# DMA transposes in place of TensorE transposes in a fused layer's second projection, and null-key scores taken for seven heads at once

**Profiler page.** One profiled execution on the slowest core, in us unless ns is written; L12 is line 12 of the kernel. 1 busy time (PEld: TensorE's weight loads), 2 busy tenths in 40 slices (PEclk: granted clock), 3 DMA queues, 4 the chain that ended last, 5 costly groups with the idle time before them and its releaser, 6 DMA issues. The chain is left out here.

```text
span 630.0 us, 15781 instructions; the slowest of 8 cores (624.2 to 630.0 us)
## 1 busy us (share of the span) xinstructions
PE 530.6 (84%) x6254; PEld 326.7 (52%) x6254; DVE 466.8 (74%) x869; ACT 420.0 (67%) x823; POOL 292.8 (46%) x381
## 2 busy tenths in 40 slices
PE   3258998999899877878876999998868899999976
PEld 2112232232233333454443988986437789889844
DVE  4597899998999014765996789876995588896365
ACT  2502788787878852545763788888874488889542
POOL 4120454554455530613761565654780255655163
PEclk9655899998999988797895899999997999999968
DMA  4485101000000009204363000002165000000600
GB/s 115 153 143 165 42 7 37 3 2 2 2 3 7 2 1 295 106 2 79 59 115 71 2 3 4 4 4 52 27 114 104 3 3 4 4 4 4 240 28 18
DMA packets 28282, 32.02 MB, mean 51 GB/s; under 512 B 6317, under 2 KB 23863, under 8 KB 27455
## 3 DMA queue, kind: packets, MB, share of 16 engines
q1 hardware_dynamic: 28209, 31.01, 20.0%
HBM read 21.63 MB, written 1.84 MB: 37 GB/s over the span
## 5 line engine op out<-in xcount | busy, mean ns | idle before, releaser
L912 ACT ACTIVATE aa_prob<-aa_psS 128x512 f32<-128x512 f32 x256 | 139.9, 598 | 56.6 <-PE aa_psS L1027 55.0
L930 DVE TENSOR_REDUCE aa_mx<-aa_psM 128x2 f32<-128x1024 f32 x128 | 148.5, 1220 | 17.2 <-PE aa_psM L1034 16.3
L1728 ACT ACTIVATE tb_hi<-b_psS 128x512 f16<-128x512 f32 x144 | 88.1, 612 | 34.5 <-PE b_psS L1620 30.2
L1783 POOL TENSOR_TENSOR tb_lo<-tb_full,tb_hi 128x512 f16<-128x512 f32 x64 | 73.9, 1156 | 72.9 <-ACT tb_full L1728 72.2
L1300 DVE TENSOR_REDUCE tb_nm<-b_psM 128x1 f32<-128x512 f32 (+7 forms) x128 | 92.0, 753 | 18.3 <-PE b_psM L1272 11.8
L1034 PE MATMUL aa_psM<-aa_k,aa_q 48*128 48x512 bf16 x256 | 77.7, 433 | 23.8 <-DVE aa_mx L930 12.2
L1619 PE MATMUL b_psS<-tb_qa,tb_ka 128*128 128x128 f16 x576 | 89.9, 223 | 2.4 <-DMA tb_qb<-tb_turned 0.5
L870 POOL TENSOR_TENSOR aa_prob<-aa_prob,aa_near 128x256 f32<-128x256 f32 x64 | 46.8, 731 | 93.4 <-ACT aa_prob L912 93.2
L1620 PE MATMUL b_psS<-tb_qb,tb_kb 94*128 94x128 f16 x576 | 89.7, 223 | 0.0
L1728 ACT ACTIVATE tb_full<-b_psS 128x512 f32<-128x512 f32 x144 | 88.2, 613 | 0.0
L1027 PE MATMUL aa_psS<-aa_q,aa_k 51*128 51x512 bf16 x256 | 81.9, 398 | 3.9 <-DMA aa_q<-aa_mT 3.9
(11 more groups left out here) (253 smaller groups left out, 1079.1 us busy)
## 6 DMA issues: line engine op xcount, KB each, us to landing
tw<-in_tw_dram SPq DMA_DIRECT2D x2, 2048.0 KB, 12.9
perm<-in_perm_dram SPq DMA_DIRECT2D x1, 2048.0 KB, 10.7
tb_kb<-tb_ka SPq DMA_DIRECT2D x8, 256.0 KB, 4.7
tb_ka<-tb_ka SPq DMA_DIRECT2D x8, 256.0 KB, 4.3
tb_qa<-in_tw_dram SPq DMA_DIRECT2D x1, 2048.0 KB, 10.1
tb_ka<-in_tw_dram SPq DMA_DIRECT2D x1, 2048.0 KB, 16.2
parts<-pa_parts SPq DMA_DIRECT2D x6, 256.0 KB, 2.6
tb_qb<-tb_qa SPq DMA_DIRECT2D x6, 256.0 KB, 3.5
```

What stands on the lines that cost most here:

```text
L912: nc.scalar.activation(prob[:, kb % 4, h, half * 512:half * 512 + 512], psS[(at * 4 + 2 * half + h) % 3][:], ACT.Exp).then_inc(exp_done, 1)
L930: v.tensor_reduce(mx[:, tile % 2, :, tile // 2], psM[which][:].rearrange("p (h q) -> p h q", h=2), AX.X, ALU.max, negate=True).then_inc(us ...
L1728: a.activation(to[:, r, :], psS[(par + u) % 2][:], ACT.Exp).then_inc(s["exp_done"], 1)
L1783: p.tensor_tensor(lo[:, r, :], full[:, r, :], hi[:, r, :], ALU.subtract).then_inc(s["lo_pool"], 1)
```

**Starting point.**

| what | value |
|---|---|
| device time, median of three runs | 631.39 us |
| the profiled execution: its time / span of its slowest core | 631.94 us / 630.0 us |
| busy share of the span: TensorE, VectorE, ScalarE, GpSimd | 84%, 74%, 67%, 46% |
| DMA moved in all / mean | 32.02 MB / 51 GB/s |
| `tb_kb<-tb_ka`, x8, 256 KB each | 4.7 us to landing |
| `tb_ka<-tb_ka`, x8, 256 KB each | 4.3 us to landing |
| `tb_qb<-tb_qa`, x6, 256 KB each | 3.5 us to landing |
| `tb_kc<-tb_ka`, x6, 256 KB each | 3.6 us to landing |

**Computes.**

```python
xn = layernorm(x) * norm_g + norm_b
q = l2norm(heads(xn @ Wq)) * q_scale
k, v = heads(x @ Wk), heads(x @ Wv)
k = concat([null_k, k]); v = concat([null_v, v])        # two null keys a head
sim = (q @ (l2norm(k) * k_scale).T) * 8 + slopes * -abs(j - i)
out = softmax(causal(sim)) @ v
x = x + merge(out) @ Wout
```

**Patch.** The TensorE transposes of the parts, their PSUM tile and the copies out of it are gone. The sync engine issues two DMA transposes for each tile, from the parts straight to `ka` and `qa`; the parts are kept in rings of three tiles instead of two, and each tile's transposes are issued once those of two tiles before have landed. ScalarE now writes the high part of k as a copy of the normalized k, where VectorE computed it a second time from PSUM. The projection's order on TensorE is projections only, then the first three maximum blocks.

In the heads, only head 0 takes its null scores with its last maximum block. Those of heads 1 to 7 are computed in one additional use of a PSUM buffer, ahead of the first turn, and kept in SBUF for all eight heads.

```diff
...
 NULL_COL = 512
+def use(n, k):
+    return n * USES + k + (n > 0 or k == USES - 1)
...
+def null_scores_b(nc, t, hf, heads, out):
+    for n in heads:
+        for q in range(NT):
+            cols = out[:, n, q * NNULL:(q + 1) * NNULL]
+            nc.tensor.matmul(cols, t["qa"][0:P, n, q * P:q * P + P], t["null_a"][:, hf * HALF + n, :], start=True, stop=False)
+            ins = nc.tensor.matmul(cols, t["qb"][0:B_M, n, q * P:q * P + P], t["null_b"][:, hf * HALF + n, :],
+                                   start=False, stop=True)
+    return ins
+def null_scores_at(t, buffer, col):
+    return t[f"psM{buffer}"][:, col:col + HALF * NT * NNULL].rearrange("p (h w) -> p h w", h=HALF)
+def other_null_scores_b(nc, t, pe, hf):
+    s = t["sems_b"][hf]
+    pe.wait_ge(s["use_done"], NULLS - 1)
+    null_scores_b(nc, t, hf, range(1, HALF), null_scores_at(t, NULLS % 2, 0)).then_inc(s["use_ready"], 1)
+def take_other_nulls_b(nc, t, dve, hf):
+    v, s = nc.vector, t["sems_b"][hf]
+    dve.wait_ge(s["use_ready"], NULLS + 1)
+    take_nulls_b(nc, t, slice(1, HALF), null_scores_at(t, NULLS % 2, 0)).then_inc(s["use_done"], 1)
+def take_nulls_b(nc, t, heads, scores):
+    v = nc.vector
+    scores = scores[:, heads, :]
+    v.tensor_reduce(t["nmax"][:, heads, :], scores.rearrange("p h (t n) -> p h t n", n=NNULL), AX.X, ALU.max, negate=True)
+    return v.tensor_copy(t["null"][:, heads].rearrange("p h t n -> p h (t n)"), scores)
 def max_scores_b(nc, t, pe, hf, n, k):
-    m, s, M = nc.tensor, t["sems_b"][hf], t[f"psM{(n + k) % 2}"]
+    m, s, M = nc.tensor, t["sems_b"][hf], t[f"psM{use(n, k) % 2}"]
     def row(x, rows, n, a, b):
         return t[x][0:rows, n, a:b]
@@ -1248,10 +1290,10 @@
         pe.wait_ge(s["rows"], 16 * (2 if hf else 3))
         pe.wait_ge(s["q_normed"], NT)
     if n == 0 and k == 1:
-        pe.wait_ge(s["k_hi"], NT)
-    if n * USES + k >= 2:
-        pe.wait_ge(s["use_done"], n * USES + k - 1)
+        pe.wait_ge(s["k_normed"], NT)
+    if use(n, k) >= 2:
+        pe.wait_ge(s["use_done"], use(n, k) - 1)
     if k == USES - 1:
         pe.wait_ge(s["null_parts"], n + 1)
@@ -1270,21 +1312,16 @@
             ins = m.matmul(M[:, col + a:col + z], row("qb", B_M, n, q * P, q * P + P),
                            row("kc", B_M, n, a, z), start=True, stop=(z < end))
         ins = m.matmul(M[:, col + q * P:col + end], t["identb"][:], t["upper"][:], start=False, stop=True)
-    if k == USES - 2:
-        for q in range(NT):
-            out = M[:, NULL_COL + q * NNULL:NULL_COL + (q + 1) * NNULL]
-            m.matmul(out, row("qa", P, n, q * P, q * P + P),
-                     t["null_a"][:, hf * HALF + n, :], start=True, stop=False)
-            ins = m.matmul(out, row("qb", B_M, n, q * P, q * P + P),
-                           t["null_b"][:, hf * HALF + n, :], start=False, stop=True)
+    if n == 0 and k == USES - 2:
+        ins = null_scores_b(nc, t, hf, (0,), null_scores_at(t, k % 2, NULL_COL))
     ins.then_inc(s["use_ready"], 1)
 def take_max_b(nc, t, dve, hf, n, k):
-    v, s, M = nc.vector, t["sems_b"][hf], t[f"psM{(n + k) % 2}"]
-    nm, nmax, null, turned = (t[x] for x in ("nm", "nmax", "null", "turned"))
-    dve.wait_ge(s["use_ready"], n * USES + k + 1)
+    v, s, M = nc.vector, t["sems_b"][hf], t[f"psM{use(n, k) % 2}"]
+    nm, turned = t["nm"], t["turned"]
+    dve.wait_ge(s["use_ready"], use(n, k) + 1)
     if k == USES - 1:
         if n > 0:
@@ -1298,15 +1335,19 @@
     last = k == USES - 2
     for q, col in (MAX_TILES if n else FIRST_TILES)[k]:
         ins = v.tensor_reduce(nm[:, q:q + 1], M[:, col:col + (q + 1) * P], AX.X, ALU.max, negate=True)
+    if n == 0 and last:
+        ins = take_nulls_b(nc, t, slice(0, 1), null_scores_at(t, k % 2, NULL_COL))
+    ins.then_inc(s["use_done"], 1)
     if not last:
-        ins.then_inc(s["use_done"], 1)
         return
-    ns = M[:, NULL_COL:NULL_COL + NT * NNULL].rearrange("p (t n) -> p t n", n=NNULL)
-    v.tensor_reduce(nmax[:], ns, AX.X, ALU.max, negate=True).then_inc(s["nm_chain"], 1)
-    v.tensor_copy(null[:], ns).then_inc(s["use_done"], 1)
-    dve.wait_ge(s["nm_chain"], n + 1)
-    dve.wait_ge(s["use_done"], n * USES + k + 1)
-    v.tensor_tensor(nm[:], nm[:], nmax[:], ALU.min).then_inc(s["nm_ready"], 1)
+    dve.wait_ge(s["use_done"], use(n, k) + 1)
+    v.tensor_tensor(nm[:], nm[:], t["nmax"][:, n, :], ALU.min).then_inc(s["nm_ready"], 1)
+def wait_turned(engine, s, name, tiles):
+    for k in tiles:
+        engine.wait_ge(s[f"{name}_done{k % 2}"], 16 * (k // 2) + 16)
...
-    psX = [t[n][:].bitcast(F16).rearrange("p (h e) -> p h e", e=P) for n in ("psS0", "psS1")]
...
+        def turn(k):
+            cols = slice(k * P, (k + 1) * P)
+            if k >= 2:
+                wait_turned(sp, s, "ka", (k - 2,))
+                wait_turned(sp, s, "qa", (k - 2,))
+            sp.wait_ge(s["k_lo"], k + 1)
+            sp.dma_start_transpose(t["ka"][:, :, cols], k_rows[:, k % 3, :]).then_inc(s[f"ka_done{k % 2}"], 16)
+            sp.wait_ge(s["q_lo"], k + 1)
+            sp.dma_start_transpose(t["qa"][:, :, cols], q_rows[:, k % 3, :]).then_inc(s[f"qa_done{k % 2}"], 16)
+        def move(i):
+            cols = slice(i * 2 * P, (i + 1) * 2 * P)
+            wait_turned(sp, s, "ka", (2 * i, 2 * i + 1))
+            if i < NT // 2 - 1:
+                sp.dma_start(t["kc"][0:DB, :, cols], t["ka"][0:DB, :, cols]).then_inc(s[f"rows{i}"], 16)
+            sp.dma_start(t["kb"][0:DB, :, cols], t["ka"][DB:P, :, cols]).then_inc(s["k_lo_moved"], 16)
+            if i < NT // 2 - 1:
+                wait_turned(sp, s, "qa", (2 * i, 2 * i + 1))
+                sp.dma_start(t["qb"][0:DB, :, cols], t["qa"][0:DB, :, cols]).then_inc(s[f"rows{i}"], 16)
         def double(i):
             cols = slice(i * 2 * P, (i + 1) * 2 * P)
             sp.wait_ge(s["k_lo_moved"], 16 * i + 16)
             sp.dma_start(t["ka"][DB:P, :, cols], t["ka"][0:DB, :, cols]).then_inc(s["k_hi_doubled"], 16)
-        for i in range(NT // 2):
-            cols = slice(i * 2 * P, (i + 1) * 2 * P)
-            if i < NT // 2 - 1:
-                sp.wait_ge(s["qa_done"], 2 * i + 2)
-                sp.dma_start(t["qb"][0:DB, :, cols], t["qa"][0:DB, :, cols]).then_inc(s[f"rows{i}"], 16)
-            if i > 0:
-                double(i - 1)
-            sp.wait_ge(s["ka_done"], 2 * i + 2)
-            if i < NT // 2 - 1:
-                sp.dma_start(t["kc"][0:DB, :, cols], t["ka"][0:DB, :, cols]).then_inc(s[f"rows{i}"], 16)
-            sp.dma_start(t["kb"][0:DB, :, cols], t["ka"][DB:P, :, cols]).then_inc(s["k_lo_moved"], 16)
+        for k in range(NT):
+            turn(k)
+            if k >= 2 and k % 2 == 0:
+                move(k // 2 - 1)
+            if k >= 3 and k % 2:
+                double(k // 2 - 1)
+        move(NT // 2 - 1)
         double(NT // 2 - 1)
     @block.tensor
     def _(pe):
-        m = nc.tensor
-        def turn(k, j):
-            pe.wait_ge(s[("q_lo", "k_lo")[j]], k + 1)
-            if k > 0:
-                pe.wait_ge(s[("qa_done", "ka_done")[j]], k)
-            for n in range(HALF):
-                src = (qp, kp)[j][:, k % 2, n, :, :].rearrange("p s e -> p (s e)")
-                ins = m.transpose(psX[j][:, n, :], src, t["identh"][:])
-            ins.then_inc(s[("qa_turned", "ka_turned")[j]], 1)
-        for j in range(2 if hf else 0, 3):
-            project_tile(nc, t, pe, hf, 0, j)
-        for i in range(NT + 1):
+        for i in range(NT):
             for j in range(3):
-                if i >= 2 and j < 2:
-                    turn(i - 2, j)
-                if i + 1 < NT:
-                    project_tile(nc, t, pe, hf, i + 1, j)
-        max_scores_b(nc, t, pe, hf, 0, 0)
-        turn(NT - 1, 1)
-        turn(NT - 1, 0)
-        max_scores_b(nc, t, pe, hf, 0, 1)
-        max_scores_b(nc, t, pe, hf, 0, 2)
+                if i or not hf or j == 2:
+                    project_tile(nc, t, pe, hf, i, j)
+        for k in range(3):
+            max_scores_b(nc, t, pe, hf, 0, k)
     @block.scalar
     def _(act):
         a = nc.scalar
-        def take_turned(k, j):
-            n = ("qa", "ka")[j]
-            act.wait_ge(s[n + "_turned"], k + 1)
-            a.activation(t[n][:, :, k * P:(k + 1) * P], psX[j][:], ACT.Copy).then_inc(s[n + "_done"], 1)
...
+        def split(k):
+            for source, to, ready, moved, name in ((kn, kp, "k_normed", "ka", "k_hi"), (qc, qp, "q_scaled", "qa", "q_hi")):
+                act.wait_ge(s[ready], k + 1)
+                if k >= 3:
+                    wait_turned(act, s, moved, (k - 3,))
+                a.activation(to[:, k % 3, :, 0, :], source[:, k % 2], ACT.Copy).then_inc(s[name], 1)
+        for i in range(NT):
+            for j, name in enumerate(("q_sq", "k_sq")):
+                act.wait_ge(s["proj"], i * 3 + j + 1)
+                if i >= 2:
+                    act.wait_ge(s["summed"], (i - 2) * 2 + j + 1)
```

(111 more changed lines are left out.)

**Outcome.** Run time went up by 1.9%.

The kernel takes 644.86 us, the median of four runs (642.11 to 645.97), where the kernel before takes 631.86 us beside it; the ratio is 1.0194 (95% interval 1.0167 to 1.0222). The change makes the kernel 13 us slower. Some executions of such a kernel are slower, with a lower granted clock on one die or on both; ratios here compare the fast ones.

The account below looks back on a forecast made before the run. The prediction took the DMA queue to replace VectorE as what bounds the second projection. From 631 us it added 12 us for late transposes and took off 5 us for null scores: 638 us, range 617 to 680.

Parts of the forecast that it names:

- The DMA queue takes the pace from VectorE, at 1.6 us for each 256 KB: Second projection: 30 transfers of 256 KB a half take 49 us on DMA, more than the eight tiles' 36 us.
- The last tile lands 8 to 10 us later: End of each half's projection: the last transposes, behind about 25 other transfers, land some 8 to 10 us later than PSUM copies.
- About 4 us of that are hidden behind earlier maxima, so that 6 us a half are lost: Each half: earlier tiles' maxima run meanwhile and hide part; 6 us lost, net of what VectorE gives back.
- the 12 us forecast: Both halves together: 6 us a half lost to late transposes, net of VectorE's gain, 12 us in all.
- VectorE gives back 0.6 us a tile: Second projection: VectorE sheds 1.03 us a tile, GpSimd stands next; about 0.6 us gained, 5 us a half, 10 in all.
- Taking the null scores of seven heads at once is worth 5 us: Heads: some 7.4 us of TensorE work moves ahead of the first turn, where TensorE waited; 5 us gained in two halves.

**Why the kernel became slower, and where the prediction was off.**

The main cause is that 16 transposes of 256 KB and 14 moves of 256 KB share one set of DMA engines in each half, and together they are slower than the engines that they relieve. The pace of a tile went from some 4.5 us, set by VectorE, to 5.75 us from the fourth tile on, set by the DMA engines, while VectorE and GpSimd got down to 3.46 us and then stood idle. A stage below is a half's projection with its first row maxima, up to the first scores. With the moves left out of the second half, the last query rows were ready 39.4 us after the stage's start; with them 52.8 us; with TensorE's transposes and the moves 41.8 us. The price can be estimated: without the moves, at a DMA share of 0.79, a tile's two transposes pass in 3.46 us, so one takes 0.79 x 3.46 / 2 = 1.37 us of all 16 engines; with the moves two tiles take 11.5 us at a share of about 1, and less four transposes that leaves 6.0 us for four moves, 1.5 us each. That it is bytes (or packets) and not the number of issues was shown from both sides: with the moves cut to an eighth of their bytes the pace was 4.55 us with as many issues, and with each move issued as two halves it was 5.6 us with more.

Point by point:

- *The DMA queue takes the pace from VectorE, at 1.6 us for each 256 KB.* This held: the estimates above, 1.37 us for a transpose and 1.5 us for a move, are near it, and on one core the first half's 30 transfers were issued from 299.80 to 344.65 us, in 44.9 us, where 49 us had been forecast for them. The Trainium skill, "Advanced Engine Details and Errata", section "X-Bar Transpose (TRN2)", says that transpose DMAs are as fast as regular ones. The traces agree, by these estimates: 1.37 against 1.5 us for the same 256 KB, the latter in pieces of 512 bytes.
- *The last tile lands 8 to 10 us later.* This held too: with the transposes by DMA alone, the null scores left in each head, the last query rows came 8.2 and 9.8 us later in the two halves.
- *About 4 us of that are hidden behind earlier maxima, so that 6 us a half are lost.* This step was too kind. With the transposes alone the stages grew by 6.8 and 8.9 us, 15.7 us in all against the 12 us forecast; only 1.4 and 0.9 us were hidden. The earlier maxima did not run meanwhile, because their own rows come through the same queue: in the whole change TensorE waited 21.3 us in two waits for moved query rows in the first half, 11.5 us at the longest.
- *VectorE gives back 0.6 us a tile.* Mis-sized, and without weight: the engines' pace fell by 1.0 us a tile, to 3.46 us, where GpSimd is busy for 4.00 of 4 us; nothing of it is seen in the time, since the rows wait for DMA.
- *Taking the null scores of seven heads at once is worth 5 us.* Mis-sized: undoing it in the changed kernel cost 2.4 us, and put alone into the kernel before it took 2.6 us off the median span of a core at its usual clock (624.6 against 627.2 us). The forecast added up the busy times of small matmuls that overlap, and took 7.4 us for seven heads. The heads of each half became only about 3 us shorter, and that is what the 112 matmuls take where they stand now, ahead of the turn (the transposed row maxima, on which the first scores wait): they follow each other every 0.03 us, as the timeline after shows:

```profile
504.50 0.17 PE L1249 MATMUL b_psM<-null_a,tb_qa 128*128 128x2 f16 x1
504.53 0.16 PE L1250 MATMUL b_psM<-null_b,tb_qb 91*128 91x2 f16 x1
504.56 0.16 PE L1249 MATMUL b_psM<-null_a,tb_qa 128*128 128x2 f16 x1
504.58 0.16 PE L1250 MATMUL b_psM<-null_b,tb_qb 91*128 91x2 f16 x1
```

  Against the kernel with the transposes alone the heads of both halves gain 6.6 us, and the stages lose 4.3 us of it again. Of these, 2.9 us lie between the last query rows and the first scores, where the 112 matmuls now stand (9.5 against 8.5 us, and 19.2 against 17.3 us), and 1.2 us ahead of the second half's last rows (52.8 against 51.6 us), where the granted clock fell more often, as told below.

The forecast of 638 us thus missed the 644.9 us by two errors of the same sign: some 4 us too little for the late rows and 2 to 3 us too much for the null scores.

A lower TensorE clock is not the main cause, but it has a share in the second half. Between the last query rows and the first scores the first half runs at a granted clock of 0.50 in both kernels, and takes 62.6 - 53.1 = 9.5 us after the change and 54.6 - 44.7 = 9.9 us before it. The start of the second stage differs: in its first and second 4 us the granted clock of the eight cores was 0.81 to 0.86 and 0.72 to 0.77 (on one core 0.50, the level of 1.2 GHz, from some 445 to 449 us), where the kernel before had 1.00 on all eight. In both kernels TensorE was busy for some 0.2 us of the stage's first 2 us, and then all the time, so why the clock fell is not shown. Its price is seen where single cores were spared: with the moves cut to an eighth the one core at 1.00 had its last query rows at 43.6 us and the other seven at 45.2 to 45.5 us; with each move in two the two cores at 1.00 had them at 49.9 and 50.3 us and the other six at 51.6 to 52.3 us. So some 1.7 of the 11.0 us by which the last rows of the second half came later may be the clock, an estimate from these two runs. The rest stays with the DMA engines: with the transposes alone six cores had 1.00 there, and their last rows came at 50.8 to 51.9 us, still 9 to 10 us later than before.

What the transposes would be worth with the moves taken off the DMA queue by another way, for instance copies on an idle engine, was not tried.

**What to carry to other kernels.**

Before work moves from an engine to DMA, count what the DMA engines already carry in that very stage, in bytes and from a row of that stage: the mean over this kernel was 51 GB/s, but a half's 14 moves needed some 21 us of all DMA engines and its 16 transposes some 22 us more, by the estimates above, in a stage where the eight tiles had passed in 36 us. A later landing was not hidden behind work whose own inputs came through the same queue. Small matmuls that overlap are priced by the distance of their starts, not by the sum of their durations: 112 of them, some 0.03 us apart, were worth 3 us of a half's heads and not 7.4 us.

**What the runs showed of the hardware that was not expected.**

A transpose of 128 by 1,024 fp16 values by DMA takes about as much of the DMA engines (some 1.37 us, estimated) as a plain move of the same 256 KB in 512-byte pieces (some 1.5 us), though the packets of the whole kernel grew from 28,282 to 62,071 for 8.34 MB more, some 250 bytes a packet. Its issue holds the sync engine for 1.23 to 1.34 us where nothing is in its way, twice the 0.6 us of a plain move, and up to 2.99 us when the DMA engines are full: a long issue here was a full queue and not a dearer instruction.

With the moves cut to an eighth, the granted clock fell to 0.50 (1.2 GHz) for some 3 us on six of the eight cores in the second half, around the end of the 112 null-score matmuls of two columns, one every 0.03 us with TensorE busy throughout. From the last query rows to the first scores these cores took 21 us, and the two others 19.4 and 19.5 us; in the profiled execution of the whole change it stayed at 1.00 there on all eight cores.
